# A register loop in place of unrolled code for the six middle pairs of heads

## The chip, the cores and the metric

The kernel runs on one core of a Trainium2 chip. The metric is the device time of one execution in microseconds (us). Engines are named as in the profile: PE is TensorE's matmul, PEld its weight load, DVE is VectorE, ACT is ScalarE, POOL is GpSimd, SP is SyncE. Each engine has a sequencer of its own that reads the engine's program and waits on semaphores.

## The reference

One transformer block on 2048 tokens of width 128, in float32. Two modulated layer norms, an attention with 16 heads of width 64, and a mixture of 8 experts of which 2 are chosen for each token, with a shared expert:

```python
h = layernorm(x) * (1 + ca) + sa
q, k, v = h @ wq.T, h @ wk.T, h @ wv.T        # 2048 x 1024, reshaped to 16 x 2048 x 64
p = softmax(q @ k.T * 64 ** -0.5)             # 16 heads, 2048 x 2048 each
x = x + ga * ((p @ v) as 2048 x 1024) @ wo.T
h = layernorm(x) * (1 + cb) + sb
x = x + gb * moe(h)                           # top 2 of 8 experts, and a shared one
```

The reshape to heads is a plain one, so head n is made from tokens 128 n to 128 n + 127 alone.

## The kernel before

Each engine has a program written out by hand, and they meet at semaphores that only count up. A prologue loads and transposes the weights and prepares head 0. Then come the 16 heads, taken two at a time as `t` = 0 to 7. An epilogue finishes the second layer norm, the gating and the experts.

A head has two halves of queries. A half of a head is a *unit*, 32 in all, and a unit has 16 key tiles `kt`. For a key tile, PE makes the scores (`scores`, L1040 to L1069: eight matmuls in pairs that run side by side, L1054, L1057, L1062 and L1067), ACT takes the exponential of them into one of 8 buffers `probs` (L710), PE weighs the values with it into one bank (`weigh`, L1079), and POOL adds it to a running sum `acc` (L757, 15 adds a unit). A unit is written as 8 steps with 4 places each: two scores, and two weighings of the step before. Side jobs hang at fixed places: `pair` (L1004) makes scores in one pair of banks from which DVE takes the row maxima for the next unit (L823, 16 in a unit), PE may make the next pair only when DVE has read the last; `q`, `k`, `v` project the next head (L983, L986; ACT copies, L646 and L649; DVE takes the low part, L818; SP swaps the halves of k by DMA, L573); `sum` (L1092), `inv` (L843, four parts) and `scale` (L851) finish the unit before; `out` (L1103, L857) projects a finished head; `shift` (L1015, L835, L565) hands the maxima over.

`units(t)` (L222) yields the four units of a pair of heads with their side jobs. Everything that differs between pairs of heads is a number computed from `t`, above all the value that each wait compares a semaphore with, such as `unit * TILES + (kt - 1)` for `exped` in `scores`, with `unit` = 4 `t` + 0 to 3. Only ACT's `copy_head` (L654) and DVE's `add_head` (L857) also take an address from the head's number. Where `t` is 0 or 7 (`END_T`) some jobs are left out or added; for 1 to 6 the body is the same. In the kernel before, `t` is a Python number in all eight passes, each value is a constant and each engine's program is one straight line.

Of the kernel before, what the change touches and what calls it, by code (L numbers as in the profile page):

```python
# [13 lines left out]
HEADS, HEAD_DIM = 16, 64  # L14
# [76 lines left out]
def build(nc, x, wq, wk, wv, wo, gate_w, w1, w2, w3, sw1, sw2, sw3, expert_bias, cond, wmod, out):  # L91
    with ExitStack() as ctx:
# [103 lines left out]
        def jobs_at(t):  # L196
            return PROLOGUE_JOBS if isinstance(t, int) and t == 0 else t * (2 * JOBS_PER_HEAD) + (PROLOGUE_JOBS - 1)
# [16 lines left out]

            return max(1, kt)

        def pairs_of_heads(body):

            for t in range(HEADS // 2):
                body(t)  # L220

        def units(t):  # L222

            first, last = (isinstance(t, int) and t == 0), (isinstance(t, int) and t == HEADS // 2 - 1)
            for p in (0, 1):
                for half in (0, 1):
                    final_head = last and p == 1
                    plan = side_jobs(half, sums=not (first and p == 0 and half == 0), project=not final_head,
                                     pairs=not (final_head and half == 1), early=not final_head,
                                     last_unit=final_head and half == 1)  # L230
                    yield p, half, t * 2 + p, t * 4 + (2 * p + half), plan
# [304 lines left out]
        def ffn_store(sp):  # L536
            for g in range(GROUPS):
                sp.wait_ge(out_ready, g + 1)
                sp.dma_start(out[0, g * BANK:(g + 1) * BANK, :].rearrange("(b p) d -> p b d", p=P),
                             x_out[g % 2].rearrange("p (b d) -> p b d", d=DIM)).then_inc(stored[g % 2], 16)  # L540
            for n in (0, 1):
                sp.wait_ge(stored[n], 16 * (GROUPS // 2))


        @block.sync
        def _(sp):
            sp.dma_start(x_in[:, 0, :], x[0, 0:P, :]).then_inc(first_loaded, 16)
            sp.dma_start(wmod_nat[:, 0:768], wmod).then_inc(wmod_loaded, 16)
            sp.dma_start(wq_nat.rearrange("p (b d) -> p b d", d=DIM),
                         wq.rearrange("(b p) d -> p b d", p=P)).then_inc(w_loaded["wq"], 16)  # L550
            sp.dma_start(wk_nat.rearrange("p (b d) -> p b d", d=DIM),
                         wk.rearrange("(b p) d -> p b d", p=P)).then_inc(w_loaded["wk"], 16)
            sp.dma_start(x_in[:, 1:16, :], x[0, P:2048, :].rearrange("(b p) d -> p b d", p=P)).then_inc(x_loaded, 16)
            sp.dma_start(wv_nat.rearrange("p (b d) -> p b d", d=DIM),
                         wv.rearrange("(b p) d -> p b d", p=P)).then_inc(w_loaded["wv"], 16)
            sp.dma_start(wo_nat, wo.rearrange("h (c d) -> h c d", d=P)).then_inc(w_loaded["wo"], 16)
            sp.dma_start(gate_nat[:, :], gate_w).then_inc(w_loaded["small"], 16)
            sp.dma_start(bias_row[:, :], expert_bias.rearrange("(a e) -> a e", a=1)).then_inc(w_loaded["small"], 16)


            def send_shift(job, target_half):

                sp.wait_ge(job_free, job.full)
                for odd in (0, 1):
                    sp.dma_start(  # L565
                        shifts[odd * HEAD_DIM:odd * HEAD_DIM + 1, target_half, :].bitcast(F32),
                        shift_sb[4 * odd:4 * odd + 4, target_half, :].bitcast(F32),
                    ).then_inc(shift_ready, 16)

            def swap(parity, i, src, dst, signal):  # L570
                cols = slice(i * BANK, (i + 1) * BANK)
                for at, to in ((HEAD_DIM, 0), (0, HEAD_DIM)):
                    sp.dma_start(dst[to:to + HEAD_DIM, parity, cols].bitcast(F32),  # L573
                                 src[at:at + HEAD_DIM, parity, cols].bitcast(F32)).then_inc(signal, 16)

            def swap_hi(casts, i, parity):
                sp.wait_ge(hi_ready, casts)
                swap(parity, i, k_hi, k_swap_hi, swapped_hi)

            def swap_lo(job, i, parity):  # L580
                sp.wait_ge(job_free, job.full)
                swap(parity, i, k_lo, k_swap_lo, swapped_lo)

            for i in (0, 1):
                swap_hi(2 + i, i, 0)
            for i in (0, 1):
                swap_lo(Job(1 + i), i, 0)
            sp.dma_start(w1_nat, w1.rearrange("e f d -> f e d")).then_inc(w_loaded["ffn"], 16)
            sp.dma_start(w3_nat, w3.rearrange("e f d -> f e d")).then_inc(w_loaded["ffn"], 16)
            sp.dma_start(w2_nat, w2.rearrange("e d f -> d e f")).then_inc(w_loaded["ffn"], 16)  # L590
            sp.dma_start(sw1_nat, sw1).then_inc(w_loaded["ffn"], 16)
            sp.dma_start(sw3_nat, sw3).then_inc(w_loaded["ffn"], 16)
            sp.dma_start(sw2_nat, sw2).then_inc(w_loaded["ffn"], 16)
            sp.wait_ge(shifts_zero, 1)
            send_shift(Job(4), 0)

            def body(t):
                local = 0
                for p, half, head, unit, plan in units(t):
                    for places in plan:  # L600
                        for jobs in places:
                            for kind, i in jobs:
                                if kind == "k":
                                    swap_hi(head * CASTS + (CASTS + 2 + i), i, 1 - p)
                                    swap_lo(Job(jobs_at(t) + local), i, 1 - p)
                                if kind == "shift":
                                    send_shift(Job(jobs_at(t) + local), 1 - half)
                                local += kind in COUNTED

            pairs_of_heads(body)  # L610
            ffn_store(sp)


        @block.scalar
        def _(act):
# [75 lines left out]
            def body(t):  # L691
                local = 0
                for p, half, head, unit, plan in units(t):
# [4 lines left out]
                    for step, places in enumerate(plan):  # L698
# [22 lines left out]
                        if step == 1 and last_head and half == 1:  # L721
                            layernorm_root(act, range(READY_BLOCKS), 3)

            pairs_of_heads(body)
            copy_pv(UNITS)
            for kind, i in EPILOGUE:
                gating_act(act, kind, i)
# [5 lines left out]
        @block.gpsimd  # L733
        def _(pool):
            pool.memset(ident[:, :], 0.0).then_inc(consts, 1)
            pool.memset(ones[:, :], 1.0).then_inc(consts, 1)
            pool.wait_ge(consts, 2)
            pool.affine_select(out=ident[:, :], in_=ident[:, :], compare_op=ALU.not_equal, fill=1.0, base=0,
                               pattern=[[-1, P]], channel_multiplier=1).then_inc(consts, 1)
            pool.memset(eps[:, :], EPS).then_inc(consts, 1)  # L740
            pool.wait_ge(consts, 3)
            pool.memset(earlier[:, :, :], 0.0).then_inc(consts, 1)
            pool.wait_ge(consts, 5)
            for e in range(1, EXPERTS):
                pool.memset(earlier[:, e, 0:e], 1.0).then_inc(consts, 1)
            pool.wait_ge(shift_ln_ready, 1)
            for b in range(POOL_FROM, BLOCKS):
                pool.tensor_scalar(x_mid[:, b, :], x_in[:, b, :], mean_var[:, b, 0:1], rstd[:, b:b + 1],
                                   ALU.subtract, ALU.mult).then_inc(normed_pool, 1)

            def add_tile(unit, half, kt):

                pool.wait_ge(exped, unit * TILES + (kt + 1))
                total = acc[:, half, :]
                if kt > 1:
                    pool.wait_ge(added, unit * (TILES - 1) + (kt - 1))
                pool.tensor_tensor(total, total if kt > 1 else probs[:, 0, :], probs[:, kt % PROBS, :],  # L757
                                   ALU.add).then_inc(added, 1)

            def body(t):  # L760
                for p, half, head, unit, plan in units(t):
                    for kt in range(1, TILES):
                        add_tile(unit, half, kt)

            pairs_of_heads(body)
            for m in range(ITEMS):
                weigh_tokens(pool, m)

# [2 lines left out]
        def _(dve):  # L771
# [135 lines left out]
                                    gate(dve, link, 0)  # L907
                                local += kind in COUNTED

            pairs_of_heads(body)  # L910
            for part in range(INVERSES):
                invert(part, LAST_SUM)
            scale_outputs(LAST_SUM, UNITS, 1)
# [5 lines left out]
        def _(pe):  # L919
# [243 lines left out]
                                    tail_job(kind, i)  # L1163
                                local += kind in COUNTED

            pairs_of_heads(body)
            for kt in (TILES - 2, TILES - 1):
                weigh(1, UNITS - 1, kt)
            for kind, i in EPILOGUE:
# [33 lines left out]
```

## Time and profile before

| what | value |
|---|---|
| median of 3 runs | 1515.81 us (1513.17 to 1517.78) |
| the profiled execution, its own time | 1513.17 us |
| its span, first to last instruction | 1511.4 us |
| instructions in the trace | 21563, PE matmul 8778, PE weight load 8778 |
| busy: PE, POOL, DVE, ACT | 1465.9, 1195.7, 932.3, 650.8 us |

The time of the execution is 1.8 us more than its span. PE's matmul times are modelled and overlap each other, so a busy PE is no proof that it runs at its best; idle time in front of an instruction, and what ended it, says more. Register, branch and semaphore instructions are not counted as busy anywhere.

### The profile page before, as it was taken

To read this page: it belongs to the slowest core of one execution; us is meant where nothing else is said; L and a number is where in the kernel's file an instruction comes from. 1 tells how busy PE (TensorE), PEld (TensorE's weight loads), DVE (VectorE), ACT (ScalarE), POOL (GpSimd) and SP (SyncE) were. 2 spreads that over 40 slices of the span, in tenths; PEclk is the share of its full clock that TensorE was granted. 3 is DMA by queue.
4 is the path that set the end of the run, shared out by engine and by line. 5 is a ranking of instruction groups with operands and counts; after the bars stand their busy time and mean duration, and the time that the engine had idled before them with its cause. 6 is when DMAs were issued, how large, how long until landed. Compare 5 with 4: busy or idle time off the path is not lost.

```text
span 1511.4 us, 21563 instructions
## 1 busy us (share of the span) xinstructions
PE 1465.9 (97%) x8778; PEld 796.5 (53%) x8778; DVE 932.3 (62%) x1017; ACT 650.8 (43%) x785; POOL 1195.7 (79%) x534
## 2 busy tenths in 40 slices
PE   5899999999999999999999999999999999998898
PEld 4455555455555555555555555555555455544555
DVE  4656666666656666666666665666666666664544
ACT  4344444444444444434444444444444444443432
POOL 1198988898888888898888888889888888975332
PEclk8799999999999999999999999999999999988999
DMA  6010101010101000010101010100001010000000
GB/s 169 1 29 1 29 1 29 1 29 1 29 1 29 1 15 15 1 29 1 29 1 29 1 29 1 29 1 15 15 1 29 1 29 1 1 1 1 7 8 14
DMA packets 22165, 24.66 MB, mean 16 GB/s; under 512 B 2730, under 2 KB 13618, under 8 KB 22066
## 3 DMA queue, kind: packets, MB, share of 16 engines
q1 hardware_dynamic: 21922, 23.28, 6.5%
q8 instruction: 69, 1.13, 0.3%
q14 instruction: 30, 0.25, 0.1%
q10 hardware_dynamic: 144, 0.00, 0.0%
HBM read 5.31 MB, written 1.05 MB: 4 GB/s over the span
## 4 chain that ended last, share of the span: by engine, by line
PE 84%; DVE 12%; POOL 2%; ACT 1%; SPq 1%; issue 1%; DMA 1%; DVEq 0%; POOLq 0%; ACTq 0%
PE ps L1079 27%; PE ps L1004 11%; PE ps L1054 7%; PE ps L1062 7%; PE ps L1057 7%; PE ps L1067 7%; DVE peak_parts L823 6%; PE ps L983 5%; DVE inv_sum L843 3%; PE ps L986 2%; PE ps L430 2%; PE ps L1103 2%; PE ps L431 2%; PE ps L412 2%; PE ps L1092 2%; POOL acc L757 2%
## 5 line engine op out<-in xcount | busy, mean ns | idle before, releaser
L757 POOL TENSOR_TENSOR acc<-acc,probs 128x1024 f32<-128x1024 f32 x448 | 1074.0, 2397 | 157.0 <-ACT probs L710 111.1
L823 DVE TENSOR_REDUCE peak_parts<-ps 128x2 f32<-128x1024 f32 x512 | 624.3, 1221 | 398.2 <-PE ps L1004 395.6
L710 ACT ACTIVATE probs<-ps 128x1024 f32<-128x1024 f32 x512 | 498.1, 1024 | 528.8 <-PE ps L1067 528.8
L1079 PE MATMUL ps<-probs,v_sb 128*64 128x512 f32 x2048 | 502.7, 606 | 0.0
L1079 PEld LDWEIGHTS ps<-probs,v_sb 128*64 128x64 f32 x2048 | 124.5, 136 | 231.0 <-issue 164.7
L1067 PE MATMUL ps<-shifts,minus 64*128 64x512 f32 x1024 | 202.3, 389 | 0.0
L1054 PE MATMUL ps<-q_hi,k_hi 64*128 64x512 f32 x512 | 201.1, 393 | 0.0
L1054 PE MATMUL ps<-q_hi,k_swap_hi 64*128 64x512 f32 x512 | 200.9, 392 | 0.0
L1062 PE MATMUL ps<-q_hi,k_lo 64*128 64x512 f32 x512 | 200.3, 391 | 0.0
L1062 PE MATMUL ps<-q_hi,k_swap_lo 64*128 64x512 f32 x512 | 200.2, 391 | 0.0
L1057 PE MATMUL ps<-q_lo,k_hi 64*128 64x512 f32 x512 | 200.1, 391 | 0.0
L1057 PE MATMUL ps<-q_lo,k_swap_hi 64*128 64x512 f32 x512 | 200.0, 391 | 0.0
L843 DVE RECIPROCAL inv_sum<-ps 128x128 f32<-128x128 f32 x128 | 116.7, 935 | 28.8 <-PE ps L1092 28.8
L1004 PE MATMUL ps<-k_swap_hi,q_hi 64*128 64x512 f32 x512 | 119.4, 462 | 10.1 <-DVE peak_parts L823 10.0
L1004 PE MATMUL ps<-k_hi,q_hi 64*128 64x512 f32 x512 | 119.3, 463 | 0.5 <-DVE peak_parts L823 0.5
L1067 PEld LDWEIGHTS ps<-shifts,minus 64*128 64x128 f32 x1024 | 97.0, 185 | 21.7
L757 POOL TENSOR_TENSOR acc<-probs 128x1024 f32<-128x1024 f32 x32 | 75.7, 2365 | 38.0 <-ACT probs L710 36.3
L400 POOL TENSOR_TENSOR probs<-hT,token_weights 128x512 f32<-128x512 f32 x32 | 40.8, 1275 | 81.3 <-PE ps L431 77.6
L1004 PEld LDWEIGHTS ps<-k_swap_hi,q_hi 64*128 64x128 f32 x512 | 48.4, 185 | 107.2 <-DVE peak_parts L823 63.1
L1062 PEld LDWEIGHTS ps<-q_hi,k_lo 64*128 64x128 f32 x512 | 94.6, 185 | 11.8
L1057 PEld LDWEIGHTS ps<-q_lo,k_hi 64*128 64x128 f32 x512 | 94.5, 184 | 11.0
L1057 PEld LDWEIGHTS ps<-q_lo,k_swap_hi 64*128 64x128 f32 x512 | 94.5, 184 | 10.7
(146 smaller groups left out, 1275.4 us busy)
## 6 DMA issues: line engine op xcount, KB each, us to landing
k_swap_hi<-k_hi SPq DMA_DIRECT2D x64, 128.0 KB, 2.3
k_swap_lo<-k_lo SPq DMA_DIRECT2D x64, 128.0 KB, 2.3
probs<-in_L_ffn_w_dram SPq DMA_DIRECT2D x2, 512.0 KB, 5.1
shifts<-shift_sb SPq DMA_DIRECT2D x64, 2.0 KB
out_dram<-probs SPq DMA_DIRECT2D x4, 256.0 KB, 2.3
x_in<-in_L_attn_x_dram SPq DMA_DIRECT2D x1, 960.0 KB, 9.0
probs<-in_L_attn_wq_dram SPq DMA_DIRECT2D x1, 512.0 KB, 4.7
probs<-in_L_attn_wk_dram SPq DMA_DIRECT2D x1, 512.0 KB, 6.2
```

What stands on the lines that cost most here:

```text
L400: pool.tensor_tensor(weighted[m % 2], hT[:, g * BANK:(g + 1) * BANK], token_weight[n % 4], ALU.mult).then_inc(weighted_ready, 1)
L710: act.activation(probs[:, kt % PROBS, :], ps[:, 2 * place:2 * place + 2, :].rearrange("p a b -> p (a b)"), ACT.Exp, scale=SCALE).then_inc( ...
L757: pool.tensor_tensor(total, total if kt > 1 else probs[:, 0, :], probs[:, kt % PROBS, :], ALU.add).then_inc(added, 1)
L823: dve.tensor_reduce(peak_parts[:, :, i // STRETCHES, i % STRETCHES], ps[:, bank:bank + 2, :], AX.X, ALU.max).then_inc(peak_free, 1)
L843: dve.reciprocal(inv_sum[:, cols], job.ps[:, cols]).then_inc(job_free if part == INVERSES - 1 else part_inverted, 1)
L983: mm = pe.matmul(job.ps[:, k * P:(k + 1) * P], w[:, at:at + P], h_head[:, :], start=True, stop=True)
L1004: mm = pe.matmul(ps[:, bank + b, :], q_hi[at, target_parity, q:q + P], keys[at, target_parity, cols], start=True, stop=True, tile_position ...
L1054: pe.matmul(ps[:, slot + b, :], hi[b][at[b], p, cols], q_hi[at[b], p, q], start=True, stop=False, tile_position=(b * HEAD_DIM, 0))
L1057: pe.matmul(ps[:, slot + b, :], hi[b][at[b], p, cols], q_lo[at[b], p, q], start=False, stop=False, tile_position=(b * HEAD_DIM, 0))
L1062: pe.matmul(ps[:, slot + b, :], lo[b][at[b], p, cols], q_hi[at[b], p, q], start=False, stop=False, tile_position=(b * HEAD_DIM, 0))
L1067: mm = pe.matmul(ps[:, slot + b, :], minus[at[b], :], shifts[at[b], half, :], start=False, stop=True, tile_position=(b * HEAD_DIM, 0))
L1079: mm = pe.matmul(ps[at:at + HEAD_DIM, PV_BANK, :], v_sb[:, p, chunk_of(kt) * HEAD_DIM:(chunk_of(kt) + 1) * HEAD_DIM], probs[:, kt % PROBS, ...
```

## The change

Each engine's call of `pairs_of_heads` now names the engine, and the six middle passes become one loop on that engine with a register as its counter: passes 0 and 7 stay written out, passes 1 to 6 are one body that runs six times. No work, order, buffer or semaphore is changed. In the loop `t` is a register value, so each number computed from it is computed by the engine's sequencer at run time, and each pass ends in an addition, a comparison and a branch.

```diff
-        def pairs_of_heads(body):
-
-            for t in range(HEADS // 2):
+        def pairs_of_heads(eng, body):
+
+            body(0)
+            with eng.Fori(1, HEADS // 2 - 1) as t:
                 body(t)
+            body(HEADS // 2 - 1)
...
-            pairs_of_heads(body)
+            pairs_of_heads(sp, body)
...
-            pairs_of_heads(body)
+            pairs_of_heads(act, body)
...
-            pairs_of_heads(body)
+            pairs_of_heads(pool, body)
...
-            pairs_of_heads(body)
+            pairs_of_heads(dve, body)
...
-            pairs_of_heads(body)
+            pairs_of_heads(pe, body)
```

## Rows read from the trace of the kernel before

**Rows 1.** The page's parts 1 and 4: busy time, and the chain that ended last.
```profile
PE 1465.9 (97%) x8778; PEld 796.5 (53%) x8778; DVE 932.3 (62%) x1017; ACT 650.8 (43%) x785; POOL 1195.7 (79%) x534
...
PE 84%; DVE 12%; POOL 2%; ACT 1%; SPq 1%; issue 1%; DMA 1%; DVEq 0%; POOLq 0%; ACTq 0%
```

**Rows 2.** Busy time by stage for six passes: length, PE, PEld, DVE, ACT, POOL, clock, DMA.
```profile
227.00:390.00 163.00, 162.65 (x1020) 87.27 (x1020) 104.33 (x102) 71.27 (x82) 143.12 (x61) 1.00 0.06 14
...
717.00:880.00 163.00, 162.65 (x1020) 87.29 (x1016) 104.21 (x102) 71.38 (x83) 143.18 (x61) 1.00 0.06 14
...
sum 979.00, PE 976.76 PEld 524.63 DVE 626.13 ACT 429.06 POOL 859.81; mean PE 162.79 PEld 87.44 DVE 104.36 ACT 71.51 POOL 143.30
```

**Rows 3.** Waits from 230 to 1210 us: who waited for whom, us, times, longest.
```profile
ACT probs L710 <- PE ps L1067: 395.5, 192, 4.6
DVE peak_parts L823 <- PE ps L1004: 298.3, 298, 2.2
...
POOL acc L757 <- ACT probs L710: 84.1, 107, 2.2
...
PE ps L1004 <- DVE peak_parts L823: 2.2, 12, 0.3
```

**Rows 4.** The chain that ended last from 696 to 712 us: start, us, what.
```profile
696.42 1.23 DVE peak_parts L823
697.65 0.86 DVE inv_sum L843
...
703.90 1.15 DVE peak_parts L823
705.05 0.04 issue
705.10 0.50 PE ps L1004 x2
```

**Rows 5.** Timeline, PE around 705 us: start, us, instruction, idle time before it.
```profile
705.09 0.19 PEld L1004 LDWEIGHTS ps<-k_swap_hi,q_hi 64*128 64x128 f32 x2 [1.06 <-DVE peak_parts L823]
705.10 0.50 PE L1004 MATMUL ps<-k_swap_hi,q_hi 64*128 64x512 f32 x2 [0.17 <-DVE peak_parts L823]
705.20 0.19 PEld L1054 LDWEIGHTS ps<-q_hi,k_swap_hi 64*128 64x128 f32 x1
705.21 0.19 PEld L1054 LDWEIGHTS ps<-q_hi,k_hi 64*128 64x128 f32 x1
```

**Rows 6.** The page's part 3, instruction queues, and part 6, issues: KB, us to landing.
```profile
q8 instruction: 69, 1.13, 0.3%
q14 instruction: 30, 0.25, 0.1%
...
k_swap_hi<-k_hi SPq DMA_DIRECT2D x64, 128.0 KB, 2.3
...
x_in<-in_L_attn_x_dram SPq DMA_DIRECT2D x1, 64.0 KB, 2.3
```

**Rows 7.** Timeline, ACT and DVE where pass 5 begins.
```profile
874.57 1.94 ACT L710 ACTIVATE probs<-ps 128x1024 f32<-128x1024 f32 x2 [2.83 <-PE ps L1067]
875.72 1.23 DVE L823 TENSOR_REDUCE peak_parts<-ps 128x2 f32<-128x1024 f32 x1 [0.85 <-PE ps L1004]
876.41 0.29 ACT L654 COPY h_head<-hT 128x128 f32<-128x128 f32 x1
878.02 1.23 DVE L823 TENSOR_REDUCE peak_parts<-ps 128x2 f32<-128x1024 f32 x1 [1.08 <-PE ps L1004]
878.96 1.94 ACT L710 ACTIVATE probs<-ps 128x1024 f32<-128x1024 f32 x2 [2.26 <-PE ps L1067]
```

**Rows 8.** Timeline, POOL over the second half of one unit and into the next.
```profile
780.09 20.27 POOL L757 TENSOR_TENSOR acc<-acc,probs 128x1024 f32<-128x1024 f32 x8 [0.32 <-ACT probs L710]
800.31 2.37 POOL L757 TENSOR_TENSOR acc<-probs 128x1024 f32<-128x1024 f32 x1
803.93 4.89 POOL L757 TENSOR_TENSOR acc<-acc,probs 128x1024 f32<-128x1024 f32 x2 [1.25 <-ACT probs L710]
```

**Rows 9.** Timeline, DVE: two operations back to back, then two with a wait between.
```profile
780.14 1.23 DVE L823 TENSOR_REDUCE peak_parts<-ps 128x2 f32<-128x1024 f32 x1
781.29 1.76 DVE L843 RECIPROCAL inv_sum<-ps 128x128 f32<-128x128 f32 x2
...
1347.39 0.21 DVE L480 TENSOR_SCALAR wvT<-wvT 128x96 f32<-128x96 f32 x1 [3.54 <-ACT wvT L450]
1347.64 0.75 DVE L481 RECIPROCAL wvT<-wvT 128x96 f32<-128x96 f32 x1
```

## The prediction

> **What bounds the kernel now.** I read the page first: PE is busy for 97% of the span and holds 84% of the chain that ended last, DVE 12% [rows 1]. The change touches only passes 1 to 6, so the next view is the busy time by stage over those: each pass takes 163 us (a pass is four units, so a unit is 40.8 us), all alike, with PE busy for 976.76 of 979 us at the full clock of 2.4 GHz, POOL for 859.81 and DVE for 626.13 [rows 2]. The waits of that stretch say the same from the other side: ACT, DVE and POOL wait for PE or for each other by the hundred us, PE waits for DVE for 2.2 us in all [rows 3]. So what can change the time is what makes PE late. The chain from 696 to 705 us shows the one place where another engine has no slack: when `inv` and `scale` share DVE with the maxima, DVE works back to back from 696.42 to 705.05 and PE's next `pair` starts 0.04 us after it ends [rows 4]. A stretch like it comes in every unit.
>
> **The change part by part.** No engine instruction is removed or added: the same matmuls, activations and adds run in the same order. Three things are new.
>
> *1. Register values in the waits.* Counting the code for one unit in the loop, PE meets about 61 waits whose value hangs on `t` (16 for `exped` in `scores`, 16 in `weigh`, 16 for `peak_free`, the rest in side jobs), ACT 45, POOL 29, DVE 25, SP 3. Each needs a register operation or two, if its value is not already there. The trace of before shows no register operation, so I bound the cost. Below: nothing, if the sequencers have time to spare. PE runs 2040 instructions in 163 us [rows 2], one in 80 ns. After DVE has released it at 705.05, six PE instructions start within 0.12 us (two loads, two matmuls, two more loads) [rows 5], 20 to 24 ns each: either they had been read ahead, or the sequencer is that fast. Both mean room: 2040 instructions by 24 ns are 49 us of the 163, which leaves 114 us for 244 waits, 0.47 us for each. What hides this is PE's own matmuls; a register wait would have to cost more than 0.47 us before PE starves on average. ACT's wait for PE averages 2.1 us (395.5 / 192) and DVE's 1.0 us (298.3 / 298) [rows 3], and these cover theirs. SP has three waits in a unit, and its transfers are due in the next head. POOL makes its adds in 2.53 us each when back to back (20.27 / 8) [rows 8]; it may take 40.8 / 15 = 2.72 us before it falls behind PE, so 0.19 us an add is its cover, and behind POOL stand ACT's `added` wait (8 buffers) and the `sum` job.
>
> The place without cover is DVE's busy stretch: nine or so operations with about 0.2 us of slack. There the next DVE instruction starts 0.08 us before the end of the one before (781.29 against 780.14 + 1.23), while across a wait for its own result it starts 0.04 us behind it (1347.64 against 1347.39 + 0.21) [rows 9]. Above, then: if no DVE instruction is read ahead any more, 0.12 us by 9 by 24 units = 26 us. Below: nothing, since in that stretch PE's `pair` is done before DVE gets to it, so that the waits are met on arrival and each operation of 0.85 us or more hides the reading of the next. I take a value near the lower end, 0.05 us a unit for the one or two operations that wait for DVE's own results: 1.2 us in 24 units.
>
> *2. The back edge.* The program is now read in a circle. PE fetched 1.13 MB of it in 69 pieces, 16 KB each, and the others together 0.25 MB [rows 6]; 1.13 MB over 17556 instructions is 64 bytes each, so a body of 2040 PE instructions with its register operations is over 130 KB. At the five taken back edges each engine has to have the body's first piece again. The trace shows no such fetch by itself. Below it costs nothing, if the piece is there or the engine has work read ahead. Above it costs one whole small transfer: 64 KB from memory lands 2.3 us after its issue, and so does a swap of 128 KB [rows 6]. Five by 2.3 us are 11.5 us. For ACT I look at the place itself: its last exponential of pass 4 starts about 875.5, then only a copy of 0.29 us, and the first of pass 5 at 878.96 after 2.26 us of waiting [rows 7]; a fetch of 2.3 us from 875.5 on ends at 877.8, before it is wanted. DVE has 1.23 us of work and 1.08 us of waiting there [rows 7], 2.31 us together. POOL has an add of 2.4 us in flight. So what decides is PE. Six instructions within 0.12 us speak for instructions that had been read ahead, and it takes 2.3 / 0.08 = 29 such to bridge the fetch. I take 0.5 us an edge, nearer the end at nothing: 2.5 us.
>
> The Trainium skill speaks against this change: "Runtime: NRT & Kernel Launch", section "Instruction fetch mechanics", says that a taken branch out of the two pages at hand breaks the sequential prefetch and stalls the engine until the target has come. By that rule alone the sum's second term would be the upper end. Its "Advanced Engine Details and Errata", section "Engine Queue Depths", gives TensorE a queue of 64 instructions; an estimate from that page's figure and the 80 ns above is 5 us of cover, by which the term would be nothing. No run here shows either yet.
>
> *3. Entering and leaving the loop*, an addition, a comparison and a branch in each pass: a handful of instructions in 163 us. By the 24 ns of [rows 5] this is under 1 us in all; I take nothing.
>
> The sum is 1.2 + 2.5 = 3.7 us. On the profiled execution (span 1511.4, time 1513.17) that gives 1516.9; it is 2.6 us below the median of the runs, 1515.81, on which my forecast stands: 1519.5 us, 0.24% more.
>
> **The rivals.** (a) *The fetch at the back edge is not covered.* For it: the rule above, and that nothing in the trace proves how far PE reads ahead. Against: [rows 5]. PE stands still at five edges for about 2.3 us: 1515.8 + 11.5 + 1.2 = 1528.5. It decides from 0.9 us an edge on (4.5 us in all, 0.3%).
>
> (b) *A register wait stops the sequencer and nothing is read ahead,* with DVE's stretch as the place. For it: DVE has no slack there [rows 4]. Against: the waits in it are met on arrival. Price: up to 26 us, 1542. It decides from 0.02 us for each of the nine operations on.
>
> (c) *POOL becomes the bound*, since each add waits for the one before. For it: 88% busy (859.81 / 979). Against: 84.1 us of waiting for ACT [rows 3], and the 0.19 us of cover an add. If an add took 2.80 us, a unit would be 42.0 instead of 40.8 us: 1515.8 + 24 x 1.2 = 1545.
>
> (d) *It becomes faster*, as shorter code is fetched with less trouble. PE's idle time in the six passes is 2.2 us [rows 2, 3], which is all that can be won by removing waits: 1513.6, within the noise. For more, the matmuls would have to follow each other faster, which nothing in the rows suggests; 0.5% would be 1508.
>
> (e) *Nothing happens at all*: every term is covered, 1515.8. It is one case with my forecast, at its lower end.
>
> **How the numbers follow.** About 0.3% or 4.5 us is what a measurement can tell from no change here. My forecast with (e): 0.50, from 1514 to 1520.3. Rival (a) 0.20, (b) 0.15 and (c) 0.05 all end slower: 0.40. For (d) with the chance that it passes 0.3%: 0.10. The predicted time is the likeliest case's, 1519.5. The range reaches from 1512, which leaves out most of (d), up to 1543, which takes in (a) and (b) to its full price and leaves out (c) and worse.
>
> **What would show it.** Right: the six passes still take 163 us each to within 0.7, PE's idle time in them stays at some us, ACT's copy L654 comes every 81.6 us. The back edges lie where L654 of every second head starts, near 387, 550, 713, 876 and 1040 us (876.41 in [rows 7], and two heads of 81.6 us each way): a hole in PE of over 1 us just there and nowhere else says (a). A longer stretch of DVE between `inv` and the `pair` after `scale`, and PE waits for L823 well above 2.2 us, say (b). POOL adds with no waiting for ACT left, and `sum` waiting for L757, say (c). The forecast would also fail if PE's pairs of matmuls were spaced wider all over, that is if reading the program becomes PE's own limit, which [rows 5] lets me think it can't.

## The result: 1.5% slower, from five holes in PE and the low clock behind them

The changed kernel takes 1537.64 us (median of 4, 1533.9 to 1538.94), the kernel before 1514.59 us in the same comparison (1513.17 to 1517.78): ratio 1.0153, 95% interval 1.0131 to 1.0175, 23 us slower. The profiled execution has a span of 1538.1 us against 1511.4, 26.7 us more.

The page of the changed kernel, parts 1, 3 and 4, against [rows 1, 6]:

```profile
span 1538.1 us, 23944 instructions
...
PE 1475.9 (96%) x8778; PEld 803.9 (52%) x8778; DVE 936.0 (61%) x1017; ACT 650.2 (42%) x785; POOL 1197.4 (78%) x534
...
q8 instruction: 79, 1.29, 0.4%
q14 instruction: 16, 0.13, 0.0%
...
PE 83%; DVE 9%; issue 4%; POOL 2%; ACT 1%; SPq 1%; DMA 1%; DVEq 0%; POOLq 0%; ACTq 0%
```

The engines do the same work. New is "issue" with 4% of the chain: time in which PE waited for nothing that the profile shows. The waits from 230 to 1210 us say where it is (who waited for whom, us, times, longest), against [rows 3]:

```profile
PE ps L1056 <- issue: 14.4, 5, 3.1
...
PE ps L1006 <- DVE peak_parts L825: 3.9, 11, 0.4
```

Five times, once at each taken back edge, 14.4 us in all. The chain around the first of them (start, us, what):

```profile
390.06 0.43 PE ps L1006 x2
390.49 2.82 issue
393.31 0.50 PE ps L1056 x2
```

What PE's sequencer did there is found by the line of the loop, which in the changed kernel is L220. Its records are marked q; the numbers are ns min/median/max of one, first and last start:

```profile
L220 SPq COMPARE_BRANCH  x6: 40/45/54, 385.1 to 1227.3; - x6
...
L220 ACTq COMPARE_BRANCH  x6: 40/45/54, 388.2 to 1230.3; - x6
L220 PEldq ALU_OP  x6: 32/32/32, 389.5 to 1231.7; - x6
L220 PEldq COMPARE_BRANCH  x6: 83/3500/3843, 389.6 to 1231.8; - x6
...
L220 DVEq COMPARE_BRANCH  x6: 50/56/67, 390.6 to 1232.8; - x6
...
L220 POOLq COMPARE_BRANCH  x6: 40/45/45, 391.7 to 1234.0; - x6
```

PE's branch takes 3.3 to 3.8 us when it is taken and 83 ns at the loop's end, when it falls through; the other engines' take 0.04 to 0.07 us either way. In the first, from 389.6 to 393.2 us, the queue that carries PE's program moved one piece (the DMA view of that window: pieces, MB, share of 16 engines):

```profile
q8 instruction: 1, 0.02, 2.0%
```

The piece started 1.0 us behind the branch and took 1.1 us; the branch ended 1.4 us after it. The hole is shorter than the branch, as PE had some work queued: the branch is read at 389.6 and PE is out of work at 390.5. All five edges have 0.9 us queued, and PE's next matmul starts 0.2 us behind the branch's end, so a hole is the branch less 0.7 us.

The holes are not the whole loss. Busy time of ten microseconds from each edge on, with the granted clock in the column behind POOL:

```profile
390.00:400.00 10.00, 7.18 (x38) 3.92 (x36) 2.45 (x2) 2.05 (x2) 6.33 (x3) 0.83 0.01 3
...
726.00:736.00 10.00, 6.97 (x30) 3.72 (x28) 2.45 (x2) 2.05 (x2) 5.50 (x3) 0.66 0.02 3
```

Before, the same place had a clock of 1.00 [rows 2]. From 0.9 us ahead of the hole's end to 1.3 us behind it, the granted clock falls to 1.2 in place of 2.4 GHz for a few us (at the first edge the matmuls follow each other by 0.23 us at first and by 0.43 us from 394.6 us on): a mean of 0.83 over 10 us is 3.4 us at half speed and costs 1.7 us, 0.66 costs 3.4 us. Four edges show 0.83 and one 0.66, so 10.2 us at most, as at two edges the clock fell before PE was back. With the holes, 14.4 + 10.2 = 24.6 us.

Where the rest of the 26.7 us lies is read from the copy that begins each pass. Passes 2 to 6, from L658 at 389.06 to L656 at 1231.24 us, are 25.8 us longer than before (L654 at 386.63 to 1202.98): the 24.6 us and about 0.17 us more at each of ten waits of PE for DVE, of which more below, come to 26.3. Pass 1 is 0.2 us longer. Pass 0, ahead of any loop, is 2.0 us longer (63.12 to 225.50 us, against 62.91 to 223.28): the granted clock from 60 to 80 us was 0.74 in this execution and 0.91 in the other. The prologue is 0.2 us longer, and all from pass 7 on is 1.6 us shorter. The change touches none of these last three.

### The profile page after: what moved, and what is told of

Read it like the earlier page. It is cut to its first block, busy times and chain, and to the rows that moved or that the text cites. A ratio compares the mean times of both kernels' runs of the same rounds, so it can differ in the third digit from the quotient of the medians.

```text
span 1538.1 us, 23944 instructions
## 1 busy us (share of the span) xinstructions
PE 1475.9 (96%) x8778; PEld 803.9 (52%) x8778; DVE 936.0 (61%) x1017; ACT 650.2 (42%) x785; POOL 1197.4 (78%) x534
## 4 chain that ended last, share of the span: by engine, by line
PE 83%; DVE 9%; issue 4%; POOL 2%; ACT 1%; SPq 1%; DMA 1%; DVEq 0%; POOLq 0%; ACTq 0%
PE ps L1081 26%; PE ps L1006 11%; PE ps L1056 7%; PE ps L1064 7%; PE ps L1059 7%; PE ps L1069 7%; PE ps L985 5%; DVE peak_parts L825 3%; DVE inv_sum L845 3%; PE ps L988 2%; PE ps L432 2%; PE ps L1105 2%; PE ps L433 2%; PE ps L414 2%; PE ps L1094 2%
## 5 line engine op out<-in xcount | busy, mean ns | idle before, releaser
L1056 PE MATMUL ps<-q_hi,k_hi 64*128 64x512 f32 x512 | 204.2, 399 | 14.4 <-issue 14.4
L1056 PE MATMUL ps<-q_hi,k_swap_hi 64*128 64x512 f32 x512 | 204.1, 399 | 0.0
L1056 PEld LDWEIGHTS ps<-q_hi,k_hi 64*128 64x128 f32 x512 | 96.1, 188 | 25.2 <-issue 16.8
```

Source lines behind the costliest of these rows:

```text
L1056: pe.matmul(ps[:, slot + b, :], hi[b][at[b], p, cols], q_hi[at[b], p, q], start=True, stop=False, tile_position=(b * HEAD_DIM, 0))
```

## The experiments

Times are medians; each ratio is to the kernel before, timed on the same chip beside it, with its 95% interval. A loss in us is worked out from the ratio; the difference of the medians is up to 2 us away from it.

**One engine's program at a time.** PE straight and the others in the loop, then PE alone in the loop:

```diff
+            if eng is nc.tensor:          # second kernel: if eng is not nc.tensor
+                for t in range(HEADS // 2):
+                    body(t)
+                return
             body(0)
             with eng.Fori(1, HEADS // 2 - 1) as t:
```

> PE's program is straight, with constants, as before; ACT, DVE, POOL and SP keep the register loop. Theory A (all of the 23 us come from PE's five taken branches: PE stands 2.6 to 3.1 us at each and then runs some us at the lower clock, 4.6 us an edge): time as before, 1515 us, ratio 1.000, no hole in PE near 390, 553, 713, 876 and 1040 us. Rival B (the other engines' register waits and branches cost PE time): a good part of the 23 us stays, say 1520 to 1535 us.

> The other half: only PE runs the register loop, the other four are straight. Theory A: 1538 us, ratio 1.015, five branches of about 3.5 us on PE. Rival B: nearer 1515 us than 1538.

Measured: with PE straight 1516.59 us, ratio 1.0014 (0.9998 to 1.003). With PE alone in the loop 1538.38 us, ratio 1.0165 (1.0127 to 1.0202), and five holes:

```profile
PE ps L1060 <- issue: 14.0, 5, 3.0
```

Nearly all of the loss is PE's. What the register waits and branches of the other four engines cost is hardly clear of the noise (2.1 us, 0.3% at most by the interval), but the traces show a place for it. Waits from 230 to 1210 us, with PE straight and the others in the loop, then with PE alone in the loop:

```profile
PE ps L1010 <- DVE peak_parts L829: 4.2, 12, 0.4
```

```profile
PE ps L1010 <- DVE peak_parts L829: 2.1, 11, 0.3
```

PE waits for DVE twice in a pass, in DVE's busy stretch. With DVE in the loop such a wait is 0.35 us, with DVE straight 0.17 to 0.18 us as before, all but one; DVE's `scale` takes 1.67 us there in place of 1.50 (medians). Twelve times 0.17 us are 2.1 us.

**Fewer taken branches, the same register waits.** PE's body holds two passes:

```diff
-            with eng.Fori(1, HEADS // 2 - 1) as t:
+            with eng.Fori(1, HEADS // 2 - 1, 2) as t:     # PE alone
                 body(t)
+                body(t + 1)
```

> PE's loop body holds two passes, so it runs three times with two taken branches in place of five; the other engines loop as in the changed kernel, PE's register waits stay. Theory A: 2 x 4.6 = 9 us over before, 1524 us, ratio 1.006, two holes. Rival C (it is the register operations on PE that cost, spread over the passes): the full 23 us stay, 1538 us.

Measured: 1524.03 us, ratio 1.0057 (1.0035 to 1.0078), 8.6 us over before; two holes of 2.9 and 3.1 us. Two edges cost 4.3 us each, five cost 4.6 us each, DVE's 2 us included: the loss goes with the taken branches and not with the register operations, of which PE ran as many (116 additions and 19 fused ones a pass).

**Can the fetch be announced?** A branch prefetch hint on PE, first at the top of each pass, then at its last unit:

```diff
-            with eng.Fori(1, HEADS // 2 - 1) as t:
+            with nc.Fori(1, HEADS // 2 - 1, engines=..., hint_back_edge=eng is nc.tensor) as t:
...
+                    if not isinstance(t, int) and p == 1 and half == 1:
+                        hint_at[0] = pe.mark_branch_hint_location()
```

> As the changed kernel, with a branch prefetch hint as the first instruction of each pass of PE's loop. Theory A with a fetch from memory behind the long branch: the branch falls from 3.5 us to about 0.1 us, no hole, and with no hole no fall of the clock either, so 1515 us. Rival D (the long branch is no fetch but the emptying of PE's queue, or the hint is not heeded): still 3 us or more a branch, 1538 us.

> As the changed kernel, with the branch prefetch hint on PE at the start of the last unit of each pass, some 540 instructions ahead of the branch, not at the pass's first instruction. If the hint at the top did nothing because it came some 2170 instructions too early: the branch falls to about 0.1 us, no hole, 1515 us. If hints do nothing for PE's branch here: 3.5 us a branch and 1538 us, as with the hint at the top.

Measured: 1539.64 us, ratio 1.0159 (1.0128 to 1.0191), and 1533.73 us, ratio 1.0122 (1.0096 to 1.0148). The first left every taken branch at 3.3 to 3.8 us. The second (its branch is at L231) changed one of five:

```profile
L231 PEldq COMPARE_BRANCH  x1: 1447/1447/1447, 389.4 to 389.4; - x1
```

The other four took 3.5 to 3.8 us. Just ahead of that one short branch the queue of PE's program moved a piece (388.0 to 389.4 us):

```profile
q8 instruction: 1, 0.02, 5.2%
```

It started 1.1 us before the branch was read; at the other nine branches that had a hint the piece started 0.9 to 1.5 us after it. With the piece 2 us earlier the branch was 2 us shorter. So the long branch is a fetch and can be shortened by fetching ahead; why the hint took once in ten stays open. At that first edge PE stood 0.7 us, and its holes sum to 12.3 us in place of 14.4. The clock stayed at 1.00 behind this hole, but also behind the last one, of 3.1 us, and is 0.83 behind the other three: 5.1 us in place of 10.2. Together this would make the version 7 us better; it is 5 us by the ratios and 7 by the medians.

**A shorter body.** Two of the eight matmuls of each score tile are left out on PE (the `q_lo` term), which brings PE's body from 2182 to 1926 instructions in the trace, under eight blocks of 256, with its head at the start of a block; beside it the straight version of the same work:

```diff
-                for b in range(2):
-                    pe.matmul(ps[:, slot + b, :], hi[b][at[b], p, cols], q_lo[at[b], p, q],
-                              start=False, stop=False, tile_position=(b * HEAD_DIM, 0))
```

> The changed kernel without the q_lo matmuls (two of the eight of each score tile, on PE alone; the scores lose their low part of q), and with the loop's first PE instruction at the start of a 256-instruction block. PE's body falls from some 2170 to some 1910 instructions, under eight blocks of 256. If PE keeps the last eight blocks, as ACT, DVE, POOL and SP seem to keep theirs (their taken branches take 0.04 to 0.07 us): PE's branch falls from 3.5 us to about 0.1 us, the holes go, and the time is that of the straight version of the same work. If PE keeps only a piece or two of its program whatever the size: the branch stays at 3.5 us and the time is some us above the straight version, though POOL may hide part of it as PE is less of a bound here.

> The kernel before (straight, all engines) without the same q_lo matmuls: the yardstick for the run with the small body. PE has 64 x 0.23 = 15 us less work in a pass, so a unit would take 37 us by PE; POOL's 15 adds of 2.53 us are 38 us, so POOL or DVE should bound it: about 163 - 10 = 153 us a pass, 1435 us in all.

Measured: 1491.74 us in the loop (ratio 0.9819, 0.9795 to 0.9842) and 1469.19 us straight (ratio 0.967, 0.9646 to 0.9694), 22.5 us apart. I had put the straight one at 1435 and overrated what the missing matmuls save. The branch did not get shorter:

```profile
L221 PEldq COMPARE_BRANCH  x7: 79/3573/3864, 219.3 to 1183.6; - x7
...
PE ps L1058 <- issue: 14.6, 5, 3.2
```

A seventh branch has come, at 219.3 us: the jump to the aligned head, ahead of the loop. PE fetched 72 pieces here and 61 in the straight version, so this body too is read anew in each pass. Below what length it would stay is not found.

**One edge for everybody.** The body holds three passes on all engines and runs twice:

```diff
-            with eng.Fori(1, HEADS // 2 - 1) as t:
-                body(t)
+            with eng.Fori(1, HEADS // 2 - 3, 3) as t:
+                for n in range(3):
+                    body(t + n)
```

> All five engines loop, but the body holds three passes and runs twice, so each engine has one taken branch. The bodies of ACT, DVE and POOL grow from 247, 194 and 178 instructions to 737, 578 and 530, SP's from 38 to 110. If a taken branch is short only because the body's first piece is still there, ACT's, DVE's and POOL's taken branch goes from 0.05 us to about 3.5 us now, as PE's, and SP's stays at 0.05 us. If ACT, DVE and POOL have short branches whatever the body: 0.05 us. Time by PE's one edge: 4.6 us over before, ratio 1.003; a branch of 3.5 us on the others runs beside PE's and on the 2 us of waiting they have there, and adds at most 1 to 2 us.

Measured: 1522.48 us, ratio 1.0036 (1.0018 to 1.0054), 5.5 us for one edge with DVE's 2 us in it, one hole of 2.9 us. The branch's own record is still short on ACT, DVE and POOL (0.04 to 0.06 us), which is not what I expected. But the first operation of the body now comes late. Around 711 to 721 us, the branch and the first register operation behind it, for ACT and SP:

```profile
L220 SPq COMPARE_BRANCH  x1: 54/54/54, 711.4 to 711.4; - x1
L220 SPq FUSED_REGOPS  x1: 59/59/59, 711.7 to 711.7; - x1
...
L220 ACTq COMPARE_BRANCH  x1: 54/54/54, 714.4 to 714.4; - x1
...
L220 ACTq FUSED_REGOPS  x1: 78/78/78, 716.9 to 716.9; - x1
```

ACT's gap is 2.5 us, DVE's 3.3 and POOL's 2.7, where the changed kernel has 0.2 to 0.3 us; SP's stays at 0.3. So these engines pay the fetch too once the body is long. Between two branches the trace has 782, 590 and 530 instructions of ACT, DVE and POOL here, and 262, 198 and 178 in the changed kernel, some more for ACT and DVE than I had counted. What they pay lies beside PE's hole.

**How much is queued when PE gets to the branch.** The last place of a pass is `weigh`, then `pair`, which waits for DVE. First the two are swapped; then both pairs of the last step go up to the last two score tiles, so that both weighings come last:

```diff
+                            pair_first = step == PAIRS - 1 and place == 3 and p == 1 and half == 1 and jobs
...
+                        if end:          # the second kernel, last step of the last unit
+                            places = [places[1], places[3], [], []]
```

> As the changed kernel, but at the last place of each pass PE makes the pair for the maxima before it weighs the last tile, not after. In the changed kernel PE's sequencer reaches the branch just when DVE's reduction has freed the bank for this last pair, so it has only that pair queued, 0.8 us of work, and the hole is 3.5 - 0.8 = 2.7 us or a little more. If that is why the fetch is not covered, 0.95 us more is queued now and the hole shrinks to some 2.0 us, against up to 0.4 us of earlier waiting for DVE: five times 0.5 us, 1535 us. If the read-ahead has nothing to do with that wait, the hole stays at 3 us.

> As the changed kernel, but in the last step of each pass PE makes both pairs for the maxima with its last two score tiles (scores, pair, scores, pair, weigh, weigh), so that both weighings, 1.9 us, can be queued behind the last wait for DVE. If the uncovered fetch is 3.5 us less what is queued: the hole goes from 2.9 to about 1.2 us, against some 0.4 us of earlier waiting for DVE. If the lower clock after the hole comes from the hole's length, it may stay away: then 1.6 us an edge, 1523 us; if it falls all the same, 3.3 us an edge, 1531 us. If queued work does not shorten the hole, 1538 us.

Measured: 1539.74 us, ratio 1.0138 (1.0109 to 1.0168), and 1533.1 us, ratio 1.0105 (1.0082 to 1.0128). The holes went as expected, from 14.4 us to these (first and second kernel):

```profile
PE ps L1056 <- issue: 11.0, 5, 2.4
```

```profile
387.06 0.50 PE L1006 MATMUL ps<-k_swap_hi,q_hi 64*128 64x512 f32 x2 [0.39 <-DVE peak_parts L825]
...
388.88 0.49 PE L1006 MATMUL ps<-k_swap_hi,q_hi 64*128 64x512 f32 x2 [0.40 <-DVE peak_parts L825]
389.31 1.94 PE L1081 MATMUL ps<-probs,v_sb 128*64 128x512 f32 x8
392.73 0.49 PE L1056 MATMUL ps<-q_hi,k_hi 64*128 64x512 f32 x1 [1.49 <-issue]
```

2.9, 2.2 and 1.4 us a hole, with 0.9, 1.4 and 2.2 us queued when the branch is read and 3.3 to 3.8 us for the branch. The clock behind the five holes of the second kernel is 1.00 each time; in the first it fell behind two of five. The time fell less than I had put it for that case (1523 us), since the two waits for DVE, 0.4 us each, are paid in all seven passes that have them, 5.5 us. With 7.2 us of holes and DVE's 2.1 us that is 14.8 of the 15.9 us; the rest is within the interval. The swap alone is not clear of the changed kernel.

**The low clock without a loop.** The straight kernel before, with one wait on PE at the end of passes 1 to 5:

```diff
+                if 1 <= t <= 5:
+                    pe.wait_ge(peak_free, (unit + 2) * PEAK_PAIRS + EARLY_PAIRS)
+                    # second kernel: pe.wait_ge(added, (unit + 1) * (TILES - 1))
```

> The kernel before, straight and with constants, with one wait added on PE at the end of passes 1 to 5: for DVE's reduction of the last pair. No branch, no fetch out of order; PE stands about 1.35 us at the five places where the changed kernel has its edges. If the lower clock needs a longer hole: 5 x 1.35 = 7 us, 1522 us, granted clock 1.00 behind it. If any hole brings it: 5 x 3.1, 1530 us.

> The same, but PE waits for POOL's last add of the unit, about 3.5 us. Theory A (the edge costs a hole and then a fall of the clock that any hole of such length brings): granted clock 0.50 behind each hole for some 3.5 us, 5 x (3.5 + 1.7) = 26 us, 1541 us, in a program with no loop at all. Rival E (the lower clock belongs to the fetch or the branch): the hole alone, 5 x 3.5 = 17.5 us, 1532 us, clock 1.00.

Measured: 1523.0 us, ratio 1.005 (1.0031 to 1.0068), and 1552.19 us, ratio 1.0219 (1.0184 to 1.0254). Waits of PE in the one and the other, then ten microseconds from two of the long holes on:

```profile
PE ps L1054 <- DVE peak_parts L823: 6.6, 5, 1.3
```

```profile
PE ps L1054 <- POOL acc L757: 19.9, 5, 4.0
```

```profile
390.00:400.00 10.00, 5.99 (x30) 3.22 (x28) 2.45 (x2) 2.05 (x2) 5.17 (x3) 0.83 0.00 0
559.00:569.00 10.00, 6.03 (x26) 3.52 (x26) 2.43 (x2) 2.05 (x2) 4.88 (x3) 0.66 0.00 0
```

Five holes of 1.3 us, 6.6 us together, cost 7.6 us by the ratio and 5.8 by the medians, and the clock behind all five is 1.00. Holes of 4.0 us sum to 19.9 us, but the kernel lost 33; the five windows show 0.83, 0.66, 0.69, 0.83 and 0.66, which is 13.3 us more, and 33.2 together. So the low clock needs no branch and no fetch: PE standing still for 4.0 us brings it. A straight program with holes of 3 us, the length of those at the edges, was not run. In the loops such a hole brings it often but not always: over all kernels, 23 of 27 holes of 2.6 to 3.2 us were followed by a low stretch. The four without are the last edge of each of the two kernels with a hint and the first two of the kernel with the shorter body.

## Why the prediction failed where it did

The range (1512 to 1543) held the time, but by luck: it reached above 1528.5 only to take in rival (b) at its full price, and that is not what came. The likeliest case, no measurable change at 1519.5 us, did not come; rival (a), given 0.20, did, at about twice its price over before. Its sign was the right one: holes of over 1 us in PE at the back edges and nowhere else.

*The step that failed is the cover of PE's fetch, "I take 0.5 us an edge".* I had read six instructions within 0.12 us [rows 5] as work that had been read ahead, or else as a fast sequencer. The runs speak for the second. PE's sequencer does not run past a wait that is not met: the loop's addition at L220 is read at 389.5 us, and DVE's reduction for which the last `pair` waits runs from 388.24 to 389.47. The other passes give the same (557.8 against 557.74, 895.5 against 895.50 us), also where pass 0, with constants in its waits, hands over to the loop (226.1 against 226.05). So what is queued at the branch is only what stands behind the last met wait, 0.9 us of work and not the 2.3 us that I needed. The Trainium skill's queue of 64 instructions for TensorE ("Advanced Engine Details and Errata", section "Engine Queue Depths") was no measure of this, as the queue never had time to fill: my estimate of 5 us of cover from it is contradicted by 0.9 measured. The Trainium skill's rule that I set against the change, that a taken branch to a page that is not at hand stalls the engine until it has been fetched ("Runtime: NRT & Kernel Launch", section "Instruction fetch mechanics"), is borne out by this trace: 3.5 us for the taken branch, 83 ns for the same branch not taken.

*The upper bound of that term, 2.3 us, was too low, for two reasons.* The fetch is 3.5 us and not the 2.3 us of a small load [rows 6]; with 0.2 us to the next matmul and less the 0.9 us queued it leaves 2.8, and 2.9 were measured. And I counted only the hole. That PE then runs at half its clock for some us, 1.7 to 3.4 us more, had no place in any case. Together 24.6 / 5 = 4.9 us an edge in the profile.

*The price of the register waits nearly held.* I had 1.2 us for 24 units, in DVE's busy stretch, and that is the place: it cost 0.17 us in every second unit, 2.1 us in all (I had the stretch bind in every unit, but PE's waits for DVE were 12 from the start [rows 3]). On PE I had counted 244 waits a pass; the trace has 135 register operations. Pass 1, the first in the loop and with no taken branch behind it, took 163.56 us between copies of the head (225.50 to 389.06 us); before it was 163.35, and the passes before differ among themselves by 0.3. A register addition takes 32 to 40 ns, and on PE it lies under other work. Rival (b) had its mechanism right on PE, where reading ahead ends at an unmet wait, but wrong in that registers bring it: constants do the same. Its price of up to 26 us in DVE's stretch did not come: PE waits for DVE for 3.9 us against 2.2 [rows 3]. Rival (c) did not come, POOL still waits for ACT for over 100 us.

*The other engines' edges* went as I had said for ACT, DVE and POOL, but not for my reason. I had covered a fetch of 2.3 us with their waits; with bodies of 262 instructions and fewer they fetched nothing, at 0.2 to 0.3 us from branch to body. The program queue of these engines moved 16 pieces in place of 30, and 47 with three passes in the body.

## What to carry to other kernels

Ahead of a loop on the engine that bounds the kernel, ask two things: whether its body is short enough to be still at hand when the branch is taken, and how much work is queued behind the last wait ahead of the branch. Multiply the taken branches by the fetch less that work, and add what the clock takes after a hole. Loops on the other engines cost little here, some 2 us, and those in the one place where DVE has no slack. A body of two passes on PE, or of three on all engines, won most of the 23 us back (8.6 and 5.5 us left); ending the body with more work that waits for nothing won a third of it (15.9 left). No version with PE in a loop was as fast as straight code.

## What the runs showed of the hardware

- A taken branch to code that had to be fetched held PE for 3.3 to 3.9 us, the same branch not taken 0.08 us. The piece of 16 KB started 0.9 to 1.5 us behind the branch and took 0.9 to 1.4 us; where a hint had it start 1.1 us ahead, the branch took 1.4 us. On ACT, DVE and POOL the time shows as a gap of 2.5 to 3.3 us behind a branch whose own record is 0.05 us, with bodies of 530 to 782 instructions, and as 0.2 to 0.3 us with 262 and fewer. A body of 1926 instructions was too long for PE.
- PE's sequencer read no further than the first wait that was not met, with constants and registers alike; it went on within 0.1 us of the end of the reduction that it waited for.
- DVE's `scale` took 1.67 us (median) with DVE in a register loop and 1.50 us in straight code, which PE paid where it waited for DVE.
- After PE had stood still for 4.0 us (five of five) or 2.6 to 3.2 us (23 of 27 over all kernels, five of five in the changed one) it ran some us at 1.2 GHz; after 2.1 to 2.4 us in two of five; after 1.2 to 1.5 us never, in five holes of a looped and five of a straight kernel, nor after one of 0.7 us.
